# A decoder layer on one core: decodes, roots, sums, maxima and the last normalisation put elsewhere

## The diff under test

The second decode of a chunk goes from before o_lo to behind x_lo, and its conversion to the next chunk; the root of the attention's mean square goes in front of x1's last three parts in a sequence's first chunk; the expert's sums go to chunks 14 and 15; the low parts of the pieces "masks" go behind o_lo; the steps at positions 6 to 11 go one further and those at 22 to 21; other pieces lie beside the first batch; the last batch's normalisation runs in pairs of token chunks, with a first Sqrt ahead of it and the scaling shared by ScalarE and VectorE.

```diff
@@ -116,11 +116,11 @@
 
 
 
-EXPERT_STEPS = {"w_maxima": 0, "w_maxima2": 1, "x_maxima": 3, "x_maxima2": 4, "columns": 6, "ratio": 6, "root": 6,
-                "smooth": 6, "rows": 7, "scale_x": 7, "max_x": 8, "scale_w": 8, "max_w": 9, "round_x": 9, "clip_x": 9,
-                "round_w": 10, "clip_w": 10, "w_scale": 11, "xq01": 13, "xq23": 14, "wq01": 15, "wq23": 16,
+EXPERT_STEPS = {"w_maxima": 0, "w_maxima2": 1, "x_maxima": 3, "x_maxima2": 4, "columns": 7, "ratio": 7, "root": 7,
+                "smooth": 7, "rows": 8, "scale_x": 8, "max_x": 9, "scale_w": 9, "max_w": 10, "round_x": 10, "clip_x": 10,
+                "round_w": 11, "clip_w": 11, "w_scale": 12, "xq01": 13, "xq23": 14, "wq01": 15, "wq23": 16,
                 "products01": 17, "rescale01": 17, "v_maxima": 18, "products23": 18, "rescale23": 18, "silu": 18,
-                "gate": 19, "a_maxima": 20, "columns2": 22, "ratio2": 22, "root2": 22, "smooth2": 22, "rows2": 23,
+                "gate": 19, "a_maxima": 20, "columns2": 21, "ratio2": 21, "root2": 21, "smooth2": 21, "rows2": 23,
                 "scale_a": 23, "max_a": 23, "scale_v": 24, "max_v": 24, "round_a": 24, "clip_a": 24, "round_v": 25,
                 "clip_v": 25, "v_scale": 25, "aq": 26, "vq": 27, "y01": 28, "rescale_y01": 28, "y23": 29,
                 "rescale_y23": 29, "sum01": 29, "sum23": 29, "e_root": 30, "shift": 30, "normalise": 30}
@@ -170,10 +170,10 @@
 PIECES_AT = {(14, "end"): (0, 1, 2), (15, "masks"): (3, 4, 5), (15, "split"): (6, 7),
              (15, "end"): tuple(range(8, FIRST_BESIDE))}
 PIECE_BANKS = (6, 7, 2, 6, 7, 3, 6, 7) + tuple((2, 5, 6, 7)[m % 4] for m in range(FIRST_BESIDE - 8)) + (
-    6, 7, 6, 7, 6, 7, 7, 6)
-PIECE_STEPS = {2: 27, 3: 28, 4: 29, 5: 30, 9: 31, 10: 32, 12: 33, 19: 34}
+    6, 7, 6, 7, 6, 7, 6, 7)
+PIECE_STEPS = {2: 27, 3: 28, 4: 29, 5: 30, 6: 31, 11: 32, 19: 33, 20: 34}
 assert len(PIECE_BANKS) == len(PIECES) and sorted(PIECE_STEPS.values()) == list(range(FIRST_BESIDE, len(PIECES)))
-SHIFT_PIECE, NORMALISE_PIECE = 9, 11
+SHIFT_PIECE, NORMALISE_PIECE = 8, 10
 RESIDUAL_PIECE, LN_ROOT_PIECE, X1_PIECE = 10, 14, 18
 DIAGS, MORE_DIAGS = 4, 6
 DIAG_OF = [m % (DIAGS + MORE_DIAGS) if m < FIRST_BESIDE else (m - FIRST_BESIDE) % DIAGS for m in range(len(PIECES))]
@@ -587,9 +587,9 @@
 WORD_LOADS = 3
 CHUNKS = B * NC
 
-EARLY_DECODES = {1: (1,), 3: (4,)}
-DECODES = {n: (n + 2,) for n in range(3, CHUNKS - 2)} | {0: (0,), 1: (2,), 2: (3,)}
-assert sorted(d for table in (EARLY_DECODES, DECODES) for ds in table.values() for d in ds) == list(range(CHUNKS))
+DECODES = {n: (n + 2,) for n in range(4, CHUNKS - 2)} | {0: (0,), 1: (1,), 2: (3,), 3: (4,)}
+SECOND_DECODES = {1: (2,), 3: (5,)}
+assert sorted(d for table in (DECODES, SECOND_DECODES) for ds in table.values() for d in ds) == list(range(CHUNKS))
 
 SCORE_BANKS = (0, 1, 2, 5)
 BANK_OF = {"qT": 0, "s0": 0, "v": 0, "kT": 1, "s1": 1, "attn": 1, "q": 2, "s2": 2, "k": 3, "kv": 3, "ss": 3, "y": 4,
@@ -639,7 +639,7 @@
                  "max_a": (12, 1), "scale_v": (12, 1), "max_v": (12, 2), "round_a": (12, 2), "v_scale": (13, 0),
                  "clip_a": (13, 0), "round_v": (13, 0), "aq": (13, 0), "clip_v": (13, 1), "vq": (13, 2),
                  "y01": (14, 0), "rescale_y01": (14, 0), "add01": (14, 1), "y23": (14, 1), "rescale_y23": (14, 1),
-                 "add23": (14, 2), "sum01": (15, 2), "sum23": (15, 2), "e_root": (15, 2), "shift": (15, 3),
+                 "add23": (14, 2), "sum01": (14, 2), "sum23": (15, 1), "e_root": (15, 2), "shift": (15, 3),
                  "normalise": (15, 3)}
 
 
@@ -1002,6 +1002,8 @@
             nc.scalar.activation(kT_hi[:, :, :], in_groups("kT", n), ACT.Copy).then_inc(kT_hi_done, 1)
             wait_full(act, "qT", n)
             nc.scalar.activation(qT_hi[:, :, :], in_groups("qT", n), ACT.Copy).then_inc(qT_hi_done, 1)
+            for d in SECOND_DECODES.get(n - 1, ()):
+                scale_values(d)
             if 0 < n < CHUNKS - 1:
                 projected(n + 1, 0)
                 projected(n + 1, 1)
@@ -1011,8 +1013,6 @@
             if c == 0 and b > 0:
                 x1_of(b - 1, range(1))
             beside(steps, n, 1)
-            for d in EARLY_DECODES.get(n, ()):
-                scale_values(d)
             beside_pieces(weights.hi, act, n, "masks")
             wait_full(act, "attn", n)
             nc.scalar.activation(o_hi[:, :, :], in_groups("attn", n), ACT.Copy).then_inc(o_hi_done, 1)
@@ -1022,15 +1022,18 @@
                 projected(n + 1, 2)
             if n + 2 < CHUNKS:
                 x_hi(n + 2)
-            if c == 0 and b > 0:
-                x1_of(b - 1, range(1, NC))
             beside_pieces(weights.hi, act, n, "split")
             for d in DECODES.get(n, ()):
                 scale_values(d)
-            beside(steps, n, 2)
+            if c > 0:
+                beside(steps, n, 2)
             wait_full(act, "ss", n)
             nc.scalar.activation(rms[:, 0, c:c + 1], bank("ss", n)[:, 0:1], ACT.Sqrt, bias=eps,
                                  scale=1.0 / E).then_inc(drain_sem("ss", n), 1)
+            if c == 0 and b > 0:
+                x1_of(b - 1, range(1, NC))
+            if c == 0:
+                beside(steps, n, 2)
             if n < CHUNKS - 1:
                 beside_pieces(weights.hi, act, n, "end")
 
@@ -1056,8 +1059,8 @@
                 beside(steps, CHUNKS - 1, 3)
             if m == LN_ROOT_PIECE:
                 ln_root_of(B - 1)
-            if m == X1_PIECE:
-                x1_of(B - 1, range(NC))
+            if X1_PIECE <= m < X1_PIECE + NC:
+                x1_of(B - 1, (m - X1_PIECE,))
 
     def pool_program(pool):
         steps = expert.pool_steps(pool)
@@ -1205,17 +1208,17 @@
             if c == 0 and b > 0:
                 scale_and_shift_of(b - 1)
             beside(steps, n, 1)
-            for d in EARLY_DECODES.get(n, ()):
-                decode(d)
-            beside_pieces(weights.lo, dve, n, "masks")
             dve.wait_ge(o_hi_done, n + 1)
             nc.vector.tensor_tensor(o_lo[:, :, :], in_groups("attn", n), o_hi[:, :, :].bitcast(F32),
                                     ALU.subtract).then_inc(o_lo_done, 1)
+            beside_pieces(weights.lo, dve, n, "masks")
             beside_pieces(weights.lo, dve, n, "split")
             for d in DECODES.get(n, ()):
                 decode(d)
             if n + 2 < CHUNKS:
                 x_lo(n + 2)
+            for d in SECOND_DECODES.get(n, ()):
+                decode(d)
             beside(steps, n, 2)
             if n < CHUNKS - 1:
                 beside_pieces(weights.lo, dve, n, "end")
@@ -1399,6 +1402,8 @@
     f_mom, f_ln_root, f_ln_inv, out_done, out_stored = (sem("f_moments"), sem("f_ln_root"), sem("f_ln_inv"),
                                                         sem("out_done"), sem("out_stored"))
 
+    f_ln_shift, last_out_done, root_loaded = sem("f_ln_shift"), sem("last_out_done"), sem("root_loaded")
+
     x1_v, out_v, w_v, v_v = (t.rearrange("b (c p) e -> b p c e", p=P)
                              for t in (x1, out, a["fside_BxS2xS2_0"], a["ctx_1024"]))
     ln_eps, ffn_eps = biases[:, 0:1], biases[:, 1:2]
@@ -1440,7 +1445,10 @@
                 weights.wait_product(sp, len(PIECES) - 1)
             sp.dma_start(xc[:, :, :], x2_v[b - 1]).then_inc(x2_in, 16)
         for c in range(NC):
-            sp.wait_ge(out_done, (B - 1) * NC + c + 1)
+            if c < NC - 1:
+                sp.wait_ge(out_done, (B - 1) * NC + c + 1)
+            else:
+                sp.wait_ge(last_out_done, 1)
             sp.dma_start(out_v[B - 1][:, c, :], xc[:, c, :]).then_inc(out_stored, 16)
         sp.wait_ge(out_stored, (B - 1 + NC) * 16)
 
@@ -1463,8 +1471,8 @@
             beside(3 * it + 1)
             beside(3 * it + 2)
 
-        def squares(b):
-            for c in range(NC):
+        def squares(b, chunks=range(NC)):
+            for c in chunks:
                 act.wait_ge(y_ps, b * NC + c + 1)
                 if c > 0:
                     act.wait_ge(y_sq, b * NC + c)
@@ -1495,9 +1503,23 @@
             beside = place(steps, output_steps, b, lambda m: weights.hi(act, m))
             for it in range(NI):
                 inner_tile(b, it, beside)
-        squares(B - 1)
-        rms_root(B - 1)
-        out_root(B - 1)
+        nc.scalar.activation(f_small[:, 1, 0:2], biases[:, 0:2], ACT.Sqrt).then_inc(root_loaded, 1)
+        act.wait_ge(root_loaded, 1)
+        for p in range(2):
+            pair = slice(2 * p, 2 * p + 2)
+            squares(B - 1, (2 * p, 2 * p + 1))
+            act.wait_ge(y_sq, (B - 1) * NC + 2 * p + 2)
+            nc.scalar.activation(f_small[:, 1, pair], f_small[:, 0, pair], ACT.Sqrt, bias=ffn_eps, scale=1.0 / E)\
+                .then_inc(f_root, 1)
+        for p in range(2):
+            pair = slice(2 * p, 2 * p + 2)
+            act.wait_ge(f_var, B + p)
+            nc.scalar.activation(f_small[:, 3, pair], f_mv[:, 1, pair], ACT.Sqrt, bias=ln_eps, scale=1.0 / E)\
```

(45 more changed lines are left out.)

## The program it belongs to

```python
# 1 linear attention, 16 heads of 32, in chunks of 128 tokens, with a decaying state kv
scores = einsum(q, k) * dmask;  out = (q * q_decay) @ kv + scores @ v
kv = r_C * kv + (k * k_decay).T @ v
attn = rms_norm(out, rms_w) @ Wo
# 2 one int8 expert per sequence (xe @ guw, silu(gate) * up, @ dw), each product as
amax_x = max(abs(x), axis=0); amax_w = max(abs(w), axis=0)         # column maxima
s = sqrt(amax_x / amax_w); xs = x / s; ws = w * s
x_scale = max(abs(xs), axis=-1) / 127; w_scale likewise            # row maxima
y = clip(round(xs / x_scale)) @ clip(round(ws / w_scale)).T * x_scale * w_scale.T
# 3 feed-forward with FP4 weights (2 x 1408 x 512 and 512 x 1408, a scale for each group of 128)
h = silu(x @ w_gate.T) * (x @ w_up.T);  y = h @ w_down.T;  y / sqrt(mean(y * y) + eps)
```

## Where the time went without the edit

| | |
|---|---|
| profiled execution | 815.23 us, span 813.4 us, 11711 instructions |
| TensorE products | 734.4 us busy (90%) |
| TensorE weight loads | 590.3 us (73%), beside the products |
| VectorE | 473.2 us (58%) |
| ScalarE | 354.7 us (44%) |
| GpSimd | 201.1 us (25%) |
| the chain that ended last | TensorE 59%, VectorE 24%, ScalarE 10%, issue 2%, DMA 2%, GpSimd 1% |
| granted TensorE clock, mean | 0.961 of full |

### One profiled run, no edit

One profiled execution on the slowest core, in us unless ns is written; L12 is line 12 of the kernel. 1 busy time (PEld: TensorE's weight loads), 2 busy tenths in 40 slices (PEclk: granted clock), 3 DMA queues, 4 the chain that ended last, 5 costly groups with the idle time before them and its releaser, 6 DMA issues.

```text
span 813.4 us, 11711 instructions
## 1 busy us (share of the span) xinstructions
PE 734.4 (90%) x4662; PEld 590.3 (73%) x4662; DVE 473.2 (58%) x911; ACT 354.7 (44%) x566; POOL 201.1 (25%) x235
## 2 busy tenths in 40 slices
PE   5898899998999898579899999999998999999992
PEld 4677678877887686358687777877777877788881
DVE  4566768783568656776625468655568454633214
ACT  4344454347453552462533463545364625522212
POOL 0444344344443459821201100211001111000000
PEclk9899999999999999759999999999999999999996
DMA  9400100102200220040001130030120030100201
GB/s 323 181 15 1 53 1 17 38 2 77 100 21 1 94 76 1 1 154 2 2 26 52 52 104 0 1 130 0 52 104 0 27 104 1 52 0 1 104 0 53
DMA packets 25408, 41.18 MB, mean 51 GB/s; under 512 B 5002, under 2 KB 7690, under 8 KB 25226
## 3 DMA queue, kind: packets, MB, share of 16 engines
q1 hardware_dynamic: 23194, 37.40, 13.5%
q10 hardware_dynamic: 2160, 3.02, 1.1%
HBM read 28.88 MB, written 11.53 MB: 50 GB/s over the span
## 4 chain that ended last, share of the span: by engine, by line
PE 59%; DVE 24%; ACT 10%; issue 2%; DMA 2%; POOL 1%; ACTq 0%; DVEq 0%; POOLq 0%
PE ps L1589 22%; PE ps L1278 11%; PE ps L1603 10%; PE ps L1362 3%; DVE small L413 3%; PE ps L1317 3%; PE ps L525 3%; PE ps L534 2%; DMA rms_col<-in_L_attn_rms_w_dram 2%; DVE masked L1197 2%; DVE w L406 2%; DVE act_s L374 2%; DVE act_s L406 1%; DVE weights L738 1%; PE ps L1345 1%
## 5 line engine op out<-in xcount | busy, mean ns | idle before, releaser
L1589 PE MATMUL ps<-x2T_hi,weights 128*128 128x512 f32 x704 | 220.0, 394 | 0.0
L1589 PEld LDWEIGHTS ps<-x2T_hi,weights 128*128 128x128 f32 x704 | 134.1, 191 | 27.9
L1589 PE MATMUL ps<-x2T_lo,weights 128*128 128x512 f32 x352 | 143.0, 406 | 0.8 <-DVE x2T_lo L1522 0.8
L1532 DVE TENSOR_TENSOR silu<-ps,silu 128x512 f32<-128x512 f32 x44 | 30.3, 689 | 147.5 <-PE ps L1589 147.5
L1603 PE MATMUL ps<-weights,h_hi 128*128 128x512 f32 x352 | 111.1, 397 | 1.8 <-DVE h_lo L1516 1.8
L1278 PE MATMUL ps<-wqkv_lo,xT_hi 128*128 128x512 f32 x192 | 81.9, 427 | 10.7 <-DVE wqkv_lo L1146 5.0
L1589 PEld LDWEIGHTS ps<-x2T_lo,weights 128*128 128x128 f32 x352 | 67.1, 191 | 15.1 <-DVE x2T_lo L1522 1.2
L1460 ACT ACTIVATE silu<-ps 128x512 f32<-128x512 f32 x44 | 26.3, 597 | 118.6 <-PE ps L1589 118.6
L1278 PE MATMUL ps<-wqkv_hi,xT_lo 128*128 128x512 f32 x192 | 77.1, 402 | 0.0
L1278 PE MATMUL ps<-wqkv_hi,xT_hi 128*128 128x512 f32 x192 | 77.1, 401 | 0.0
L1603 PEld LDWEIGHTS ps<-weights,h_hi 128*128 128x128 f32 x352 | 64.5, 188 | 15.1 <-DVE h_lo L1516 2.5
(11 more groups left out here) (170 smaller groups left out, 1357.5 us busy)
## 6 DMA issues: line engine op xcount, KB each, us to landing
w<-in_fside_BxS2xS_dram SPq DMA_DIRECT2D x4, 1024.0 KB, 5.3
x_dram<-xb SPq DMA_DIRECT2D x4, 1024.0 KB, 4.3
xc<-x_dram SPq DMA_DIRECT2D x4, 1024.0 KB, 5.5
x_in<-in_x_dram SPq DMA_DIRECT2D x15, 256.0 KB, 3.4
xb<-x_dram SPq DMA_DIRECT2D x3, 1024.0 KB, 5.6
out_dram<-xc SPq DMA_DIRECT2D x3, 1024.0 KB, 4.7
z<-in_x_dram SPq DMA_DIRECT2D x3, 768.0 KB, 5.2
x_dram<-z SPq DMA_DIRECT2D x3, 768.0 KB, 3.5
```

Of the source, the lines that this page charges most:

```text
L1532: nc.vector.tensor_tensor(silu[:, it % 2, :], ps[5][:, :], silu[:, it % 2, :], ALU.mult)\
L1589: last = nc.tensor.matmul(dst[:, :], lhs, rhs, start=(k == 0 and n == 0), stop=(k == NK - 1 and n == 2))
```

## Forecast, written ahead of the run

The prediction took TensorE to bound the kernel, busy 734.4 of 813.4 us. Its terms (decodes 7, statistics 3, feed-forward 3, tail 2, root 0) sum to 15 us, of which it kept 13.5: 800 us, range 792 to 808.

## Measured

New time over old: 0.9834, so faster.

The changed kernel took 801.2 us in the median of four runs (798.36 to 803.44), the kernel before 813.71 us: ratio 0.9834, 95% interval 0.9807 to 0.9862. Beside later runs of the kernel before it was 800.4 against 815.4 us: ratio 0.9813, 0.9784 to 0.9842. The forecast was 800 us.

The account below looks back on a forecast made before the run.

Parts of the forecast that it names:

- the early decodes in front of o_lo: Chunks 1 and 3: moving the decodes behind attn's low part frees about 9 us; 7 counted.
- 1.5 us off its sum: Whole kernel: of the sum of 15 us, 13.5 kept, since delays beside each other partly overlap.
- The reading of the waits: Chunks 1 and 3: 4.2 + 1.75 + 2.95, about 9 us, over a plain chunk of about 17.2; 7 counted.
- the second decode would hold up kT_lo: Next chunk: second decode stands before kT_lo, hidden by 5.5 us of projections; slower case: 4 us each in chunks 2, 4, 5.
- The statistics' term: Between attention and feed-forward: expert's statistics leave VectorE's queue for chunks 14 and 15, where VectorE waits anyway; 3 us.
- The first column maxima: Beside the feed-forward: TensorE's wait for them, 3.6 us in two visible places, falls away one position later.
- The total counted for the feed-forward: Expert's work beside the feed-forward: first maxima later, max_w behind a gated product, second maxima earlier; 3 us in all.
- The column maxima of the expert's second product: Beside the feed-forward: second maxima move forward by one, counted within the 3 us in all.
- a wait on GpSimd's gate: Second maxima one earlier may wait there; slower case: they stall TensorE in three batches for 3 us each.
- The tail: Kernel's end: table load of 1.28 us hidden, one of four scaling operations (1.92 us) left, smaller operations double; 2 us.
- The root's order: Root ahead of x1's rest: bank freed earlier for the k projection, but x_maxima after chunk 4 waits longer; 0.

## Looking back

### Why the prediction was right, and which of its terms were not

**The main cause is the early decodes in front of o_lo.** TensorE's output product needs o_lo, the low part of attn, and in chunks 1 and 3 VectorE first decoded a block of packed words and ScalarE converted it. TensorE waited 4.2 and 3.0 us there; over all chunks its waits for o_lo fell from 9.7 to 1.6 us. With only these decodes moved behind the low part the kernel took 804.73 us against 815.87, ratio 0.9858; with all other parts of the change and the decodes left in place it took 809.99 us, ratio 0.9933. So the decodes carry the larger share, 11.1 us beside 5.9 for all the rest. The whole was measured twice, at 0.9834 and 0.9813. The product of the two ratios, 0.979, fits the second measurement and not the first, so whether the parts overlap, for which the prediction took 1.5 us off its sum, stays open.

**The reading of the waits was right and a little small.** The prediction took the excess of chunks 1 and 3 over a plain chunk, 9 us with the slow product behind chunk 1's wait, and kept 7 for fear that the second decode would hold up kT_lo, the low part of the next chunk's keys. In the profile 8.36 us came out: chunk 2 idles only 0.78 us. The runs gave 11.1 us, and what follows such a wait varies: in the profile before the granted clock fell to 0.76, a mean of its two levels, behind chunk 1's wait only; in the kernel with all but the decodes it fell behind both, and chunk 4 took 19.53 us instead of 16.76. From chunk 0 to chunk 4 three profiles with the early decodes took 77.50, 80.97 and 81.15 us, five without them 68.9 to 69.2. With the decodes moved, the profiles of the changed kernel and of the kernel with that move alone show a clock of 1.00 from chunk 1 to chunk 4. The Trainium skill (TensorE: Matmul & The Clock Gate, What's actually happening) says that the clock is gated to half by default and that recent activity releases it; the rows agree, 1.00 while TensorE is kept busy and 0.76 in the 6.7 us behind a wait of 4.2 us, though not behind every wait: in that same profile it stayed at 1.00 behind chunk 3's.

**The statistics' term was right in size but not as a net.** The prediction counted 3 us from taking the expert's sums out of VectorE's queue before the feed-forward. With them put back, the stretch from chunk 14's output product to the first down product grew by 3.9 us, from 60.84 to 64.71. The change as a whole won only 1.5 there in the two profiles compared, because chunk 15's output product came 2.0 us later: 0.6 by the sums in front of o_lo, the rest by the timelines through weight pieces whose low parts now stand behind o_lo. The prediction had overlooked that TensorE runs two further pieces in front of that product, in banks that these low parts must free first. Even the 1.5 is not sure: a second profile with the old order took 62.26 us over this stretch and a third 60.33, four with the new order 60.4 to 60.8.

**The first column maxima were the step that failed.** The prediction said that TensorE's wait for them falls away when they come one position later. It did: between the first two down products of a batch 1.8 us of idle time are gone. But everything that follows on VectorE, the scaling of x, its row maxima, the scaling of w, came one position later as well, and TensorE then waited for the row scales: over the next two tiles it idles 3.2 us instead of 0.6. With only these steps put back the kernel took 796.29 us against 800.4, 4.1 us less. The total counted for the feed-forward, 3 us, came out near (2.4 in the profile) because of two other parts. The column maxima of the expert's second product, which also moved by one position, won 1.4 us each in batches 1 and 2, where the prediction feared a wait on GpSimd's gate. Batch 0 won 1.6 us in all, although the later first maxima cost it 2.9: of the 4.5 us that make up for this, 1.5 lie where these second maxima stand, and the other 3.0 lie in its first tiles, where the weight pieces were placed anew; that placing was not run alone.

**The tail was worth 3.0 us and not 2, in part for another reason.** From the tenth down product of the last batch to the end, every profiled kernel with the old end took 20.7 us and every one with the new end 17.6 to 17.7. The prediction counted the hidden table load of 1.28 us and one scaling instead of four at the end, less some doubled small operations. By the timelines nearly all of the gain lies in front of the first residual, which starts 0.15 us behind the last product instead of 2.95. Of these 2.8 us the table load is 1.28; the other 1.5 come from working in pairs, which takes the second pair's two sums of squares out from in front of the first pair's residuals. From the first residual to the end it is 11.9 us instead of 12.15, so the shared scaling brought only about 0.2 after the doubled operations. These three were not run apart.

**The root's order was small, as forecast, by two opposite parts.** The root of the attention's mean square went in front of x1's last three parts, and the prediction put that at nothing. In one execution with this alone chunk 5 became 2.2 us longer. By the timeline, the conversion of the chunk's decoded words, 2.1 us on ScalarE, came ahead of these parts together with the root; the column maxima of x1 wait for them and stand before kT_lo. Chunks 9 and 13 became shorter by 2.0 and 0.9 us, 1.6 of which are the clock in the profile of the kernel before. At a full clock that is a loss of about 0.9 us.

The forecast of 800 us against 801.2 and 800.4 measured thus rests on the right main cause; that it came so close is partly luck, the decodes undercounted, the net of the statistics overcounted, and the first maxima counted with the wrong sign.

### What to carry to other kernels

Find the operand that the bound engine waits for last, and move work that nobody needs soon from in front of it to behind it; compare the stages of a loop by the distance between the same product, and the stage that is longer shows the price. When a chain of steps on one engine is moved by one position, a wait that disappears at its head may come back at its end, so read the waits of every step of the chain. Price an idle stretch of TensorE with the slow products behind it, which one profile may show and the next may not.

### What the hardware showed beside this

The first three moment operations of the expert's sums, on 4 columns, took 1.0 us each in the changed kernel while GpSimd worked on the weight diagonals. Operations of the same size took 0.15 to 0.17 us right after the diagonals, and in the tail of the kernel before, where GpSimd was idle. Timeline of the changed kernel:

```profile
317.21 3.04 POOL L704 TENSOR_TENSOR scale_diag<-ident_ones,scale_cols 128x512 f16<-128x512 f32 x3
...
318.20 1.07 DVE L79 TENSOR_TENSOR e_mv<-e_stats 128x4 f32<-128x4 f32 x1
...
320.38 0.15 DVE L83 TENSOR_TENSOR e_mv<-e_mv 128x4 f32<-128x4 f32 x1
```

So the first three of these operations took 3.0 us in front of o_lo (317.27 to 320.31) where the same three take 0.35 us in that tail (806.39 to 806.74). The Trainium skill (SBUF — State Buffer, Who interferes with whom) says that a VectorE instruction with two SBUF inputs contends with a GpSimd instruction that reads SBUF, and that the later one is blocked until the first is done; the 1.0 us matches the diagonals' spacing in this trace, 3.04 us for three. No run here separated the two engines at this place, and in the kernel before an operation of the same group with a single tensor input also took 0.97 us beside the diagonals (at 336.88), so two inputs alone do not account for all of it.
